# Four graph layers: the low half of x of graph 1 on VectorE in one operation, and new orders of all engines' queues

## What was changed

The low half of x of graph 1 was made on GpSimd in two operations, one that writes 16 x into a buffer and one that subtracts the high half. It is made on VectorE by one operation that scales and subtracts, as that of graph 0 is. GpSimd's stage that adds x and bias of graph 1 no longer waits for it. The lists of SyncE, GpSimd, ScalarE, VectorE and TensorE get new orders, with the same stages in them otherwise. The diff is cut: of the long lists of ScalarE, VectorE and TensorE it shows the parts at the start and around the sums of the convolution and the gates.

```diff
@@ -389,16 +389,16 @@
...
-                (at_load, 0, 0), (edges_load, 0), (edges_load, 1), (x_load, 0), (consts_load,), (at_load, 0, 1),
-                (at_load, 0, 2), (at_load, 0, 3), (w_rel_load,), (w_gcn_load,), (bias_rows_load,), (at_load, 1, 0),
-                (a_load, 0), (x_load, 1), (rel_b_load,), (a_load, 1), (at_load, 1, 1), (w_back_load, 0),
-                (w_back_load, 1), (w_back_load, 2), (store, 0, 0), (store, 0, 1), (store, 1, 0), (store, 1, 1)])
+                (edges_load, 0), (edges_load, 1), (at_load, 0, 0), (consts_load,), (x_load, 0), (at_load, 0, 1),
+                (at_load, 0, 2), (at_load, 0, 3), (w_back_load, 0), (w_rel_load,), (w_gcn_load,), (x_load, 1),
+                (bias_rows_load,), (a_load, 0), (at_load, 1, 0), (a_load, 1), (rel_b_load,), (at_load, 1, 1),
+                (w_back_load, 2), (w_back_load, 1), (store, 0, 0), (store, 0, 1), (store, 1, 0), (store, 1, 1)])
             sp.wait_ge(s["stored"], 2 * 16 * GRAPHS)
 
...
@@ -463,18 +463,6 @@
                 p.tensor_copy(ident_h[:], ident_f).then_inc(s["idents_done"], 1)
                 p.tensor_copy(ident_b[:], ident_f).then_inc(s["idents_done"], 1)
 
-            def x_scaled_last():
-
-                last = graph[GRAPHS - 1]
-                pool.wait_ge(x_loaded[GRAPHS - 1], 16)
-                x_scaled_at.append(step(p.tensor_scalar(last.x_bias, last.x_in, SX, None, ALU.mult)))
-
-            def x_lo_last():
-                last = graph[GRAPHS - 1]
-                pool.wait_ge(s["x_hi_done"], GRAPHS)
-                pool.wait_ge(pool_step, x_scaled_at[0])
-                lo_part(last.x[1], last.x_bias, last.x[0]).then_inc(x_lo_done[GRAPHS - 1], 1)
-
             def gin_diagonal():
 
                 stepped()
...
@@ -528,8 +516,6 @@
                     .then_inc(s[NORM_DONE[k]], 1)
 
             def x_and_bias(g):
-                if g == GRAPHS - 1:
-                    pool.wait_ge(x_lo_done[g], 1)
                 pool.wait_ge(x_loaded[g], 16)
                 pool.wait_ge(s["rel_b_loaded"], 16)
                 nc.gpsimd.tensor_tensor(graph[g].x_bias, graph[g].x_in, rel_b, ALU.add).then_inc(s["x_bias_done"], 1)
...
@@ -614,14 +600,13 @@
-                (constants,), (idents,), (vectors,), (gcn_fold,), (x_scaled_last,), (x_lo_last,), (x_and_bias, 0),
-                (gin_diagonal,), (norm_power, 0, 0), (x1, 0), (w_gcn_lo,), (weights_lo, 3), (x_and_bias, 1),
-                (norm_power, 1, 0), (x1, 1), (sums_of_taps, 0), (weights_lo, 4), (weights_lo, 5), (x2, 0),
-                (sums_of_taps, 1), (weights_lo, 6), (hidden_lo_first, 0), (x2, 1), (hidden_lo_first, 1),
-                (features, 0), (h1_lo, 0), (h1_sum, 0), (h1_sum_lo, 0), (features, 1), (h1_sum, 1), (h1_lo, 1),
-                (x3T_and_shift, 0), (kernel_lo, 0, 0), (kernel_lo, 0, 1), (kernel_lo, 0, 2), (kernel_lo, 0, 3),
-                (h1_sum_lo, 1), (x3T_and_shift, 1), (kernel_lo, 1, 0), (kernel_lo, 1, 1), (kernel_lo, 1, 2),
-                (kernel_lo, 1, 3)])
+                (constants,), (idents,), (vectors,), (gcn_fold,), (x_and_bias, 0), (norm_power, 0, 0), (x1, 0),
+                (x_and_bias, 1), (weights_lo, 3), (w_gcn_lo,), (gin_diagonal,), (weights_lo, 4), (norm_power, 1, 0),
+                (x1, 1), (weights_lo, 5), (x2, 0), (sums_of_taps, 0), (sums_of_taps, 1), (weights_lo, 6),
+                (hidden_lo_first, 0), (x2, 1), (hidden_lo_first, 1), (h1_sum, 0), (h1_lo, 0), (features, 0),
+                (h1_sum_lo, 0), (x3T_and_shift, 0), (features, 1), (h1_lo, 1), (h1_sum, 1), (kernel_lo, 0, 0),
+                (h1_sum_lo, 1), (kernel_lo, 0, 1), (kernel_lo, 0, 2), (x3T_and_shift, 1), (kernel_lo, 0, 3),
+                (kernel_lo, 1, 0), (kernel_lo, 1, 1), (kernel_lo, 1, 2), (kernel_lo, 1, 3)])
 
 
...
@@ -881,28 +866,28 @@
-                (warm_table,), (at_hi, 0, 0), (x_hi, 0), (at_hi, 0, 1), (at_hi, 0, 2), (relation_rows,),
-                (at_hi, 0, 3), (a_hi_first, 0), (a_hi_first, 1), (a_hi_first, 2), (w_rel_hi,), (a_hi_first, 3),
-                (at_hi, 1, 0), (ax_hi, 0), (sum_rows, 0), (atx_hi, 0), (a_hi_last, 0), (x_hi, 1), (bias_rows,),
-                (a_hi_last, 1), (at_hi, 1, 1), (w_back_hi, 0), (sum_rows, 1), (w_back_hi, 1), (atx_hi, 1),
-                (w_back_hi, 2), (ax_hi, 1), (w_back_hi, 3), (bias_rows_hi,), (x1_hi, 0), (w_back_scaled, 3),
...
+                (warm_table,), (at_hi, 0, 0), (x_hi, 0), (at_hi, 0, 1), (relation_rows,), (at_hi, 0, 2),
+                (a_hi_first, 0), (at_hi, 0, 3), (a_hi_first, 1), (a_hi_first, 2), (a_hi_first, 3), (w_rel_hi,),
+                (x_hi, 1), (bias_rows,), (sum_rows, 0), (atx_hi, 0), (ax_hi, 0), (a_hi_last, 0), (at_hi, 1, 0),
+                (w_back_hi, 0), (bias_rows_hi,), (w_gcn_hi,), (a_hi_last, 1), (at_hi, 1, 1), (sum_rows, 1),
+                (w_back_hi, 1), (atx_hi, 1), (ax_hi, 1), (w_back_hi, 2), (x1_hi, 0), (w_back_hi, 3), (w_back_hi, 4),
...
@@ -1003,6 +988,11 @@
                 first = graph[0]
                 dve.wait_ge(s["x_hi_done"], 1)
                 lo_from(first.x[1], first.x_in, first.x[0], SX).then_inc(x_lo_done[0], 1)
+
+            def x_lo_last():
+                last = graph[GRAPHS - 1]
+                dve.wait_ge(s["x_hi_done"], GRAPHS)
+                lo_from(last.x[1], last.x_in, last.x[0], SX).then_inc(x_lo_done[GRAPHS - 1], 1)
 
             def xT_copy(g):
 
...
@@ -1303,45 +1293,45 @@
-                (zero_products,), (at_lo, 0, 0), (edge_product,), (x_lo_first,), (zero_biases,), (at_lo, 0, 1),
-                (xT_copy, 0), (at_lo, 0, 2), (relation_rows_hi,), (at_lo, 0, 3), (a_lo_first, 0), (relation_ranks,),
-                (a_lo_first, 1), (a_lo_first, 2), (sum_cols, 0), (a_lo_first, 3), (w_rel_lo,), (at_lo, 1, 0),
-                (ax_lo, 0), (atx_lo, 0), (a_lo_last, 0), (relation_max, 0, 0), (shift_rows,), (relation_max, 0, 1),
-                (relation_max, 0, 2), (a_lo_last, 1), (relation_sum_first, 0), (sum_cols, 1), (at_lo, 1, 1),
-                (xT_copy, 1), (relation_max, 0, 3), (relation_sum_last, 0), (norm_variance, 0, 0), (atx_lo, 1),
-                (ax_lo, 1), (w_back_lo, 0), (relation_max, 1, 0), (x1_lo, 0), (bias_ranks,), (relation_max, 1, 1),
-                (p1_lo, 0), (relation_max, 1, 2), (relation_sum_first, 1), (g1_lo, 0), (relation_max, 1, 3),
...
+                (zero_products,), (zero_biases,), (edge_product,), (at_lo, 0, 0), (x_lo_first,), (xT_copy, 0),
+                (relation_rows_hi,), (relation_ranks,), (at_lo, 0, 1), (a_lo_first, 0), (at_lo, 0, 2),
+                (a_lo_first, 1), (sum_cols, 0), (a_lo_first, 2), (a_lo_first, 3), (at_lo, 0, 3), (x_lo_last,),
+                (w_rel_lo,), (atx_lo, 0), (shift_rows,), (ax_lo, 0), (a_lo_last, 0), (relation_max, 0, 0),
+                (xT_copy, 1), (relation_max, 0, 1), (at_lo, 1, 0), (a_lo_last, 1), (sum_cols, 1), (at_lo, 1, 1),
+                (relation_max, 0, 2), (relation_max, 0, 3), (relation_sum_first, 0), (relation_sum_last, 0),
+                (norm_variance, 0, 0), (atx_lo, 1), (ax_lo, 1), (relation_max, 1, 0), (bias_ranks,), (x1_lo, 0),
+                (relation_max, 1, 1), (relation_max, 1, 2), (relation_sum_first, 1), (p1_lo, 0),
+                (relation_max, 1, 3), (relation_sum_last, 1), (norm_variance, 1, 0), (g1_lo, 0), (skip_sum, 0),
...
+                (w_back_lo, 7), (right_rows, 0), (x3T_lo, 1), (kernel_tile, 0, 0), (kernel_tile, 0, 1),
+                (conv_sum_first, 0), (kernel_tile, 0, 2), (conv_sum_even, 0), (kernel_tile, 0, 3), (right_rows, 1),
+                (kernel_tile, 1, 0), (w_back_lo, 8), (kernel_tile, 1, 1), (conv_sum_last, 0), (kernel_tile, 1, 2),
+                (conv_sum_first, 1), (msg_lo, 0), (conv_sum_even, 1), (kernel_tile, 1, 3), (conv_sum_last, 1),
+                (xc_lo, 0), (msg_lo, 1), (nmp_lo, 0), (n_pre, 0, 0), (n_pre, 0, 1), (n_pre_sum, 0, 0),
...
@@ -1852,37 +1842,37 @@
-                (warm_up, 4), (warm_up, 4), (warm_up, 2), (warm_up, 2), (warm_up, 2), (edge_terms,),
-                (transpose_x, 0), (adjacency_x, 0, 0), (adjacency_x, 0, 1), (adjacency_x, 0, 2), (transpose_a, 0),
-                (transpose_a, 1), (transpose_a, 2), (adjacency_x, 0, 3), (adjacency_x_lo, 0, 0), (transpose_a, 3),
-                (adjacencyT_x, 0, 0), (adjacency_x_lo, 0, 1), (adjacencyT_x, 0, 1), (adjacencyT_x, 0, 2),
-                (adjacency_x_lo, 0, 2), (adjacency_x_lo, 0, 3), (adjacencyT_x, 0, 3), (adjacencyT_x_lo, 0, 0),
-                (sums, 0), (adjacencyT_x_lo, 0, 1), (adjacencyT_x_lo, 0, 2), (adjacencyT_x_lo, 0, 3),
-                (shift_products,), (warm_late, 2), (relations, 0, 0), (relations, 0, 1), (adjacencyT_x, 1, 0),
-                (relations, 0, 2), (adjacency_x, 1, 0), (adjacencyT_x_lo, 1, 0), (adjacencyT_x, 1, 1),
-                (relations, 0, 3), (transpose_x, 1), (adjacency_x, 1, 1), (adjacencyT_x_lo, 1, 1), (sums, 1),
-                (adjacency_x_lo, 1, 0), (adjacency_x_lo, 1, 1), (relations, 1, 0), (relations, 1, 1), (gcn_p1, 0),
...
```

(89 more changed lines are left out.)

47 lines of the change are left out of this document (removed).

## The program it belongs to

```python
def _L0_gnn_ref(features, A1, A2, W, W_edges, b):
    ...
    A_fwd = [A1, A2, shifted]
    A_list = A_fwd + [jnp.swapaxes(a, 1, 2) for a in A_fwd]
    A_list.append(eye)
    A = jnp.stack(A_list, axis=0)
    HW = jnp.einsum('bnf,rfo->rbno', features, W[:, :F]) + jnp.einsum('rd,rdo->ro', W_edges, W[:, F:])[:, None, None, :]
    AHW = jnp.einsum('rbnm,rbmo->rbno', A, HW)
    out = jnp.max(AHW, axis=0) + b
    return out
def _L1_gnn_ref(x, adj, ...):
    h = _bn(x, bn1_gamma, bn1_beta, bn1_mean, bn1_var)
    out = _lrelu(_gcn(h, adj, w1, b1))
    out = _bn(out, bn2_gamma, bn2_beta, bn2_mean, bn2_var)
    out = _lrelu(_gcn(out, adj, w2, b2))
    skip = _gcn(h, adj, w_skip, b_skip)
    return out + skip
def _L2_gnn_ref(x, adj, eps, W1, b1, W2, b2):
    aggregated = jnp.einsum('bnm,bmd->bnd', adj, x)
    h = (1.0 + eps) * x + aggregated
    h = jax.nn.relu(h @ W1 + b1)
    return h @ W2 + b2
def _L3_gnn_ref(x, mask, ...):
    xc = jnp.transpose(x, (0, 2, 1))
    h = _bn(_conv1d(xc, conv1_w, 0), bn1_g, bn1_b, bn1_m, bn1_v)
    h = jax.nn.relu(h)
    h = _bn(_conv1d(h, conv2_w, 8), bn2_g, bn2_b, bn2_m, bn2_v)
    x_conv = jnp.transpose(jax.nn.relu(h + xc), (0, 2, 1))
    s = x @ w_se.T + b_se
    sq = jnp.sum(s * s, axis=-1)
    dist = sq[:, :, None] + sq[:, None, :] - 2.0 * jnp.einsum('bnd,bmd->bnm', s, s)
    A = jnp.exp(-dist) * mask
    msg = jax.nn.relu(x @ w_msg.T + b_msg)
    x_nmp = jnp.einsum('bnm,bmd->bnd', A, msg)
    x_in = jnp.concatenate([x_conv, x_nmp], axis=-1)
    gi = x_in @ w_ih.T + b_ih
    gh = x @ w_hh.T + b_hh
    ...
    r = jax.nn.sigmoid(gi_r + gh_r)
    z = jax.nn.sigmoid(gi_z + gh_z)
    nn_ = jnp.tanh(gi_n + r * gh_n)
    return (1.0 - z) * nn_ + z * x
x = _layernorm(x + _L0_gnn_ref(x, adj, adj, ...), axis=-1)
x = _layernorm(x + _L1_gnn_ref(x, adj, ...), axis=-1)
x = _layernorm(x + _L2_gnn_ref(x, adj, ...), axis=-1)
x = _layernorm(x + _L3_gnn_ref(x, adj, ...), axis=-1)
```

## Baseline

| what | value |
|---|---|
| time, median of 3 runs | 129.32 us (128.99 to 130.81) |
| the profiled execution's own time | 129.33 us |
| its span on the slowest core | 127.5 us (cores 126.0 to 127.5) |
| PE busy | 111.2 us, 87% |
| DVE busy | 92.2 us, 72% |
| ACT busy | 77.9 us, 61% |
| POOL busy | 63.8 us, 50% |
| chain that ended last | PE 37%, DVE 21%, POOL 19%, ACT 8%, issue 6%, DMA 4% |

### One profiled run, no edit

The page is one execution under the profiler, slowest core; times in us unless marked ns, Lnnn a source line. Parts: engine busy times, 40 slices in busy tenths (PEclk is TensorE's granted clock), DMA queues, the critical chain, the costliest instruction groups (busy, mean ns, idle before and its releaser), DMA issues.

```text
span 127.5 us, 2319 instructions; the slowest of 8 cores (126.0 to 127.5 us)
## 1 busy us (share of the span) xinstructions
PE 111.2 (87%) x770; PEld 67.5 (53%) x770; DVE 92.2 (72%) x255; ACT 77.9 (61%) x175; POOL 63.8 (50%) x121
## 2 busy tenths in 40 slices
PE   6999999999799987999667999899999898999410
PEld 2337556664457643546344479666875553469200
DVE  0549997999877974848999926825449683998991
ACT  4249969704785738491755792379993286374361
POOL 8079707910659057877052068605999957200000
PEclk9996899999999999999999999999999999999985
DMA  3799899930000000000000000000000000000014
GB/s 100 130 280 287 275 290 321 348 120 0 3 3 5 0 0 0 0 0 5 0 0 0 0 0 5 3 0 0 5 0 0 0 0 5 0 0 0 0 30 134
DMA packets 4990, 7.49 MB, mean 59 GB/s; under 512 B 482, under 2 KB 2786, under 8 KB 4852
## 3 DMA queue, kind: packets, MB, share of 16 engines
q1 hardware_dynamic: 4980, 7.36, 19.1%
HBM read 6.83 MB, written 0.52 MB: 58 GB/s over the span
## 4 chain that ended last, share of the span: by engine, by line
PE 37%; DVE 21%; POOL 19%; ACT 8%; issue 6%; DMA 4%; SPq 2%; DVEq 0%; POOLq 0%
PE psum L1369 14%; DMA at_in<-in_adjT_dram 4%; POOL a_lo L417 4%; POOL row L591 3%; DVE stats L1028 3%; PE psum L1447 3%; PE psum L1364 2%; PE psum L1406 2%; POOL h_lo L417 2%; PE psum L1365 2%; DVE pair_lo L1161 2%; POOL w_lo L417 2%; PE psum L1359 2%; PE psum L1360 2%; POOL row L502 2%
## 5 line engine op out<-in xcount | busy, mean ns | idle before, releaser
L1364 PE MATMUL psum<-h_hi,w_hi 128*128 128x256 f16 (+1 forms) x52 | 11.8, 274 | 0.0
L1365 PE MATMUL psum<-h_hi,w_lo 128*128 128x256 f16 (+1 forms) x52 | 11.7, 272 | 0.0
L417 POOL TENSOR_TENSOR a_lo<-a_in,a_hi 128x512 f16<-128x512 f32 x8 | 9.5, 1212 | 2.3 <-ACT a_hi L632 2.3
L1359 PE MATMUL psum<-at_hi,pair_hi 128*128 128x512 f16 x24 | 9.1, 380 | 1.5 <-ACT pair_hi L726 1.2
L1369 PE MATMUL psum<-at_hi,pair_lo 128*128 128x512 f16 x32 | 9.2, 379 | 0.2 <-DVE pair_lo L1116 0.2
L1092 DVE TENSOR_REDUCE row<-psum 128x128 f32<-128x896 f32 x8 | 8.7, 1082 | 0.7 <-PE psum L1369 0.7
L1360 PE MATMUL psum<-at_lo,pair_hi 128*128 128x512 f16 x24 | 9.1, 379 | 0.0
L502 POOL TENSOR_SCALAR row<-row,rstd,shift 128x128 f32<-128x128 f32 x16 | 7.3, 470 | 2.7 <-DVE shift L1067 2.4
L929 DVE SCALAR_TENSOR_TENSOR at_lo<-at_in,at_hi 128x512 f16<-128x512 f32 (+1 forms) x6 | 5.2, 872 | 4.3 <-ACT at_hi L636 4.3
L726 ACT ACTIVATE pair_hi<-row,shift,rstd 128x128 f16<-128x128 f32 x16 | 6.6, 482 | 2.6 <-DVE shift L1067 1.4
L632 ACT ACTIVATE pair<-psum 128x256 f16<-128x256 f32 (+1 forms) x10 | 3.9, 424 | 6.8 <-PE psum L1369 6.7
(11 more groups left out here) (262 smaller groups left out, 368.0 us busy)
## 6 DMA issues: line engine op xcount, KB each, us to landing
w_raw<-in_weights_dram SPq DMA_DIRECT2D x1, 1088.0 KB, 12.3
at_in<-in_adjT_dram SPq DMA_DIRECT2D x4, 256.0 KB, 5.5
at_in<-in_adjT_dram SPq DMA_DIRECT2D x2, 512.0 KB, 7.8
a_in<-in_adj_dram SPq DMA_DIRECT2D x2, 512.0 KB, 7.9
w_raw<-in_weights_dram SPq DMA_DIRECT2D x1, 642.0 KB, 11.0
row<-in_x_dram SPq DMA_DIRECT2D x2, 256.0 KB, 6.5
out_dram<-row SPq DMA_DIRECT2D x4, 128.0 KB, 2.2
w_raw<-in_weights_dram SPq DMA_DIRECT2D x1, 448.0 KB, 6.7
```

The source lines that it names most:

```text
L417: return nc.gpsimd.tensor_tensor(dst, src, hi, ALU.subtract)
L1359: nc.tensor.matmul(dst, hi, other[0], start=start, stop=False)
L1364: nc.tensor.matmul(dst, weights[0], hi, start=start, stop=False)
L1365: nc.tensor.matmul(dst, weights[1], hi, start=False, stop=False)
```

## On the chip

Run time went up by 0.61%.

The changed kernel takes 130.17 us (median of 20 runs, 129.05 to 131.35), the kernel before 129.21 us (20 runs, 128.40 to 130.81). The ratio is 1.0061, with a 95% interval of 1.0037 to 1.0084: slower by 0.6%, where 0.8% faster was forecast.

What follows compares the result with a forecast made beforehand. TensorE was taken to bound the kernel where most of the change acts. The terms -0.8, -0.5, +0.2 and +0.1 us sum to -1.0 us, giving 128.3 us, 8 times in 10 between 126.6 and 129.9 us.

Steps and rivals of the forecast that it cites:

- the zero products' new place: Front, 10 to 14 us: four warm-up products moved behind edge terms and first adjacency product return half the clock loss, -0.8 us.
- the back weights ahead of the relation weights and graph 1's adjacency: Load order: moving the first back weight load ahead of these loads costs +0.2 us.
- The low half of x of graph 1 by VectorE: VectorE gains one operation, GpSimd loses two; only graph 1's products, late in TensorE's queue, need it: +0.1 us.
- the earlier shifted x3: Late part: GpSimd shifts graph 1's x3 before the distance kernels' low parts, so VectorE's convolution sum gains: -0.5 us.
- The end: Kernel's end: graph 1's chain of last gate, transposes and norm keeps its form; no term in the sum.
- The other side: Late graph 1 adjacency transfers and VectorE's added 752 ns delay adjacency products and relation maxima 1 to 2 us: 130.6 us.

## Review

### Why the prediction was wrong

The forecast was 128.3 us, 0.9 us less than the kernel before. Measured were 130.17 us against 129.21 us: 0.96 us more by the medians, a ratio of 1.0061.

**The main cause.** VectorE's first relation maximum, the end of the front, starts 3.05 us later (24.46 us instead of 21.41 us, mean of the cores), and that eats all that the other orders give. Two moves do it. SyncE now issues the load of x of graph 0 behind the constants and 0.6 us later, and ScalarE starts the high half of x at 8.9 us (mean of the cores) instead of 6.3 us. And four zero products of TensorE moved from ahead of all work to behind the first adjacency product, which waits for x; with TensorE at its lower rate they take 1.71 us of the chain on the slowest core, ahead of the transposes of x. VectorE waits for these transposes, and from there on it has 11.3 us and more of work without a pause up to the first relation maximum. With the first five loads and the zero products put back, and everything else as changed, the kernel took 126.70 us, 3.5 us less than the changed kernel and 2% less than the one before (ratio 0.9795, 0.9743 to 0.9847). With the loads alone put back the ratio was 0.9939, with the zero products alone 0.9883. Within the loads, three things moved at once (edge loads first, the first adjacency part later, x behind the constants); which of them delays x by how much wasn't tried.

**The clock, step by step.** The forecast took -0.8 us for the zero products' new place, half of the 1.7 us that the low clock costs from 10 to 14 us. That step failed, and its sign was wrong: with the zero products alone put back the first relation maximum comes 1.06 us earlier. The forecast looked at what zero products might do for the clock and not at what they wait for. With ten of them ahead instead of fourteen the edge terms follow at 5.3 to 5.6 us already, and behind them TensorE waits for the high half of x on seven of the eight cores, for 3.5 us on core 6; the other four zero products stand behind that wait. On core 6 TensorE was busy for 0.00 us from 8 to 10 us, and the granted clock was 0.63 there and 0.50 up to 14 us, the lower of the two levels (1.2 and 2.4 GHz); in the kernel before it had been 1.00 up to 10 us and low from there to 14 us. So the low stretch became longer instead of shorter. The premise also held for three cores only: in the kernel before, the clock fell on cores 1, 6 and 7, and they have the first relation maximum at 22.2 us, the other five at 20.7 to 21.2 us. In the changed kernel it fell on five cores, and on the other three TensorE had not come up from the lower rate (edge terms 3.35 us instead of 1.77). With the first five loads and the zero products both put back it fell on one core, with the zero products alone put back on all eight: while x is late, fourteen zero products don't bridge the wait either.

**The loads.** The forecast counted +0.2 us for the back weights ahead of the relation weights and graph 1's adjacency, and gave no price to x and constants changing places. With the old five loads and the old place of the zero products, and the back weights still in their new place, the first relation maximum is at 21.8 us, against 21.4 us before: about 0.4 us for all other orders of the front together. The price that was left out, the late x, was larger: with the first five loads alone put back the first relation maximum comes 1.6 us earlier.

**The low half of x of graph 1 by VectorE.** The forecast counted +0.1 us. With this part alone changed in the kernel before, it cost 0.8% (130.29 us against 129.36 us). With it alone undone in the changed kernel, nothing was gained that can be told from the noise (130.72 us against 129.17 us before, ratio 1.0113, 1.0048 to 1.0179; the changed kernel's is 1.0061, 1.0037 to 1.0084). So its price was set too low in the old orders, and it isn't the cause of the result. The forecast's reason was that the products that need it come late in TensorE's list. But in the kernel before the first relation maximum stood right behind VectorE's own operations, and with the added operation, and with its neighbour made longer by GpSimd's sum beside it, the maximum and all behind it came 1.2 to 1.4 us later.

**The late part.** The forecast took -0.5 us for the earlier shifted x3, bounded by TensorE's 0.58 us of idle time from 100 to 110 us. The direction was right and the size was off: the stretch from the last y3 to the last convolution sum takes 23.85 us instead of 26.81, on all cores alike. In that stretch TensorE's idle time went from 0.94 us to nothing, so two thirds of the gain is work of TensorE that now lies elsewhere, in pauses that the bound left out: from the last relation maximum to the last y2 it is idle for 0.81 us instead of 1.76, from the last convolution sum to the last candidate for 0.62 instead of 1.40, and behind that for 6.26 instead of 6.74 (means of the cores). That the shift of x3 alone brings this isn't shown. With GpSimd's late list put back alone the kernel took 138.86 us, as VectorE's new list then waits for the shift (6.8 us on one core), which says that the lists must fit one another and not what each is worth.

**The end.** The forecast said that it keeps its form. It did in sum: +0.76 us up to the last candidate and -0.78 us behind it.

**The other side.** The forecast also gave a way to 130.6 us, and the measured 130.17 us is near it by luck. It had the transfers of graph 1's adjacency and VectorE's added operation hold up the front, while the clock falls all the same. The clock did fall and the front was held up, but it was the transfer of x of graph 0 and the place of the zero products that did it.

**Slowest and mean core.** By the mean of the cores the changed kernel is 0.06 us longer, and by the time of the slowest 0.96 us. The forecast summed stages of one core. At the first relation maximum the cores lie 3.1 us apart, where it was 1.5 us, and three of them lose another 1.6 us to a fall of the clock between y2 and y3; the slowest one counts.

### What to carry to other kernels

Filler work for TensorE that stands behind an instruction that waits for a transfer comes too late to bridge the wait, and then delays real work, as the four zero products did here. When orders change, price first the load that the first real work needs, and follow what the busiest engine of that stretch (here VectorE) waits for. Read the clock on all cores before pricing it: here it had fallen on three of eight. A gain found in one late stretch can be hidden by a loss in the front: compare the traces stretch by stretch and core by core before judging a change of many orders by its time.
